# Graph mixing accumulated onto scaled own values in PSUM, inner norm and affine as two VectorE passes, rectifiers folded

**Trace summary.** One profiled execution on the slowest core, in us unless ns is written; L12 is line 12 of the kernel. 1 busy time (PEld: TensorE's weight loads), 2 busy tenths in 40 slices (PEclk: granted clock), 3 DMA queues, 4 the chain that ended last, 5 costly groups with the idle time before them and its releaser, 6 DMA issues.

```text
span 1374.2 us, 32826 instructions
## 1 busy us (share of the span) xinstructions
PE 1190.4 (87%) x9920; PEld 685.6 (50%) x9920; DVE 1210.6 (88%) x3756; ACT 811.5 (59%) x1567; POOL 958.8 (70%) x1749
## 2 busy tenths in 40 slices
PE   3555899999999999999999999999999999999984
PEld 1223555555555555555555555555555555555542
DVE  6455999999999999999999999999999999999974
ACT  2454666656656665666566556655666566656653
POOL 2244777777777777777777777777777777777763
PEclk9778999999999999999999999999999999999996
DMA  8000000000000000000000000000000000000000
GB/s 320 1 8 7 26 14 26 27 26 12 25 25 25 12 25 25 21 17 25 25 17 21 25 25 12 25 25 25 12 25 25 25 12 25 25 25 13 20 12 18
DMA packets 29562, 37.84 MB, mean 28 GB/s; under 512 B 11504, under 2 KB 28016, under 8 KB 29264
## 3 DMA queue, kind: packets, MB, share of 16 engines
q1 hardware_dynamic: 29520, 37.34, 8.4%
HBM read 24.74 MB, written 12.58 MB: 27 GB/s over the span
## 4 chain that ended last, share of the span: by engine, by line
POOL 50%; issue 26%; DVE 17%; PE 3%; ACT 3%; DVEq 1%; POOLq 1%; ACTq 0%
POOL co L410 8%; POOL cg L407 7%; POOL yg L431 5%; POOL sm L383 4%; POOL x L420 4%; POOL sm L369 4%; POOL sc L369 4%; POOL hrow L415 3%; DVE cx L1011 3%; POOL hrow L379 2%; POOL sy L369 2%; POOL s L369 2%; POOL keep L383 2%; POOL sm L401 1%; DVE sy L1094 1%
## 5 line engine op out<-in xcount | busy, mean ns | idle before, releaser
L748 PE MATMUL bank<-wg,hT 128*128 128x384 f16 x3456 | 621.6, 329 | 0.0
L748 PEld LDWEIGHTS bank<-wg,hT 128*128 128x128 f16 x3456 | 319.2, 98 | 220.3 <-issue 40.2
L431 POOL TENSOR_TENSOR yg<-y,gout 128x512 f32<-128x512 f32 x128 | 165.6, 1294 | 8.0 <-DVE y L1083 8.0
L768 PE MATMUL bank<-hv,attT 128*128 128x384 f16 x768 | 147.7, 329 | 1.9 <-DVE attT L1003 1.9
L410 POOL TENSOR_TENSOR co<-cg,lnb 128x384 f32<-128x384 f32 x128 | 139.2, 1087 | 10.0
L554 ACT ACTIVATE ex<-small,sm 128x64 f32<-128x64 f32 x128 | 39.9, 312 | 179.5 <-DVE sm L954 178.1
L547 ACT ACTIVATE hT<-turn 128x768 f16<-128x768 f16 x128 | 103.4, 808 | 70.3 <-PE turn L702 70.3
L756 PE MATMUL small<-ident,att 128*128 128x128 f16 x256 | 36.2, 223 | 124.2 <-DVE att L991 124.2
L996 DVE TENSOR_TENSOR hv<-bank,hv 128x384 f16<-128x384 f32 x256 | 140.8, 550 | 2.7 <-ACT hv L561 0.4
L369 POOL TENSOR_TENSOR sc<-sc,m_half 128x1 f32<-128x1 f32 x64 | 55.3, 865 | 123.9 <-DVE sc L1041 123.9
L407 POOL TENSOR_TENSOR cg<-cn,lnw 128x384 f32<-128x384 f32 x128 | 127.7, 998 | 6.0 <-DVE cn L1027 4.0
(11 more groups left out here) (120 smaller groups left out, 2681.1 us busy)
## 6 DMA issues: line engine op xcount, KB each, us to landing
xr<-x SPq DMA_DIRECT2D x64, 192.0 KB, 2.3
out<-res SPq DMA_DIRECT2D x64, 192.0 KB, 1.9
stage_gcn<-w_gcn SPq DMA_DIRECT2D x6, 576.0 KB, 6.7
stage_in<-w_in SPq DMA_DIRECT2D x1, 3072.0 KB, 16.1
adjr<-adj SPq DMA_DIRECT2D x64, 32.0 KB, 2.0
stage_gcn<-w_out SPq DMA_DIRECT2D x1, 1536.0 KB, 6.5
gout<-g_out SPq DMA_DIRECT2D x1, 512.0 KB, 9.9
lnw<-ln_w SPq DMA_DIRECT2D x1, 384.0 KB, 9.2
```

The costliest lines, as they stand in the source:

```text
L431: pool.tensor_tensor(yg[:, cols], y[:, cols], gout[:, cols], ALU.mult).then_inc(yg_done, 1)
L748: last = pe.matmul(bank[kind][:, 0:D], hT[layer][:, a, c, :], wg[:, layer, b, kind, c, :], start=False, stop=(n == 3 * KC - 1))
L768: last = pe.matmul(dst, attT[layer][:, kind, a, :], hv[layer][:, kind, b, :], start=(kind == UP and (a, b) == (HI, HI)), stop=(kind == LOW ...
```

**Old kernel.**

| what | value |
|---|---|
| time, median of 3 runs (lowest to highest) | 1377.11 us (1376.36 to 1377.69) |
| the profiled execution, its span | 1374.2 us |
| VectorE busy, whole span / 700 to 800 us | 88% / 93.82 of 100 us |
| TensorE matmul busy, whole span / 700 to 800 us | 87% / 92.48 of 100 us |
| GpSimd busy, whole span / 700 to 800 us | 70% / 75.62 of 100 us |
| ScalarE busy, whole span / 700 to 800 us | 59% / 61.05 of 100 us |
| granted TensorE clock, 700 to 800 us | 1.00 |
| VectorE value correction (L996), mean of one, 400 to 1200 us | 0.550 us |
| VectorE norm pass of a layer (L1027), mean of one, same stretch | 0.476 us |
| GpSimd gain and offset passes (L407, L410), mean of one, same stretch | 0.998 and 1.090 us |

**Reference program.**

```python
delta = a * adjacency_matrix
attn = delta / (jnp.sum(delta, axis=-1, keepdims=True) + 1e-10)
hl = h @ wl.T + b_l
hs = h @ ws.T + b_s
hr = h @ wr.T + b_r
ctx = einsum('bij,bjd->bid', attn * upper, hl) + diag_a[..., None] * hs + einsum('bij,bjd->bid', attn * lower, hr)
mean = ctx.mean(-1, keepdims=True)
var = ctx.var(-1, keepdims=True)
o = (ctx - mean) / jnp.sqrt(var + LN_EPS) * g + beta
return (jax.nn.relu(o), None)
```

**Modification.** Own values are scaled in place in their PSUM bank, and the mixing products accumulate onto them there; the separate sum is gone. The statistics are read from PSUM. The norm and affine are two passes on VectorE, `centre` and `rescale`, in place of one on VectorE and two on GpSimd. The rectifiers are a maximum inside `second_lo` and `residual`, which go from GpSimd to VectorE. The first norm goes from VectorE to ScalarE, with its shift from GpSimd; a small row sum goes from VectorE to GpSimd. In ScalarE's list `second_hi` comes ahead of `out_round`, directly behind `tanh`.

```diff
@@ GpSimd
+                pool.wait_ge(n0_rstd, t.count())
+                times(s0[:, 11:12], s0[:, 12:13], s0[:, 10:11]).then_inc(n0_shift, 1)
...
+                times(s[:, 21:22], s[:, 2:3], row_eps[:, :]).then_inc(small_done[layer], 1)
+                pool.tensor_tensor(s[:, 5:6], s[:, 21:22], s[:, 3:4], ALU.add).then_inc(sums_done[layer], 1)
...
-            def norm_affine(layer, t):
-            def second_lo(t):
-            def residual(t):
@@ ScalarE
+            def first_norm(t):
+                act.wait_ge(n0_shift, t.count())
+                act.activation(z0[:, :], xr[:, t.r, :], ACT.Identity, bias=s0[:, 11:12],
+                               scale=s0[:, 10:11]).then_inc(n0_z, 1)
...
-                act.activation(selfv[layer][:, :], bank[2][:, 0:D], ACT.Copy,
+                act.activation(bank[2][:, 0:D], bank[2][:, 0:D], ACT.Copy,
                                scale=sm[layer][:, 8:9]).then_inc(self_done[layer], 1)
...
                 act.activation(hrow[1][:, HI, :], co[0][:, :], ACT.Relu).then_inc(h2_hi, 1)
-                act.activation(co[0][:, :], co[0][:, :], ACT.Relu).then_inc(relu_done[0], 1)
-            def relu_out(t):
...
                 on(c, tanh, 0)
+                on(a, second_hi)
                 on(d, out_round)
-                on(a, second_hi)
@@ TensorE
                 pe.wait_ge(val_lo[layer], t.count(2))
+                pe.wait_ge(self_done[layer], t.count())
...
+                        last = pe.matmul(bank[2][:, 0:D], attT[layer][:, kind, a, :], hv[layer][:, kind, b, :],
+                                         start=False, stop=(kind == LOW and a == LO), skip_group_check=True)
...
                 on(b, transpose_att, 1)
                 on(c, project, 0)
                 on(b, mix, 1)
@@ VectorE
-            def context(layer, t):
-            def normalize(layer, t):
-            def first_norm(t):
+            def context_stats(layer, t):
                 dve.wait_ge(mixed[layer], t.count())
+                dve.bn_stats(sm[layer][:, 10:16], bank[2][:, 0:D]).then_inc(cx_stat[layer], 1)
+            def centre(layer, t):
+                dve.wait_ge(cx_stat[layer], t.count(2, 2))
+                dve.scalar_tensor_tensor(cg[layer][:, :], bank[2][:, 0:D], sm[layer][:, 16:17], lnw[:, layer, :],
+                                         ALU.subtract, ALU.mult).then_inc(cx_done[layer], 1)
+            def rescale(layer, t):
+                dve.wait_ge(cx_rstd[layer], t.count())
+                dve.scalar_tensor_tensor(co[layer][:, :], cg[layer][:, :], sm[layer][:, 20:21], lnb[:, layer, :],
+                                         ALU.mult, ALU.add).then_inc(co_done[layer], 1)
+            def second_lo(t):
+                dve.wait_ge(h2_hi, t.count())
+                dve.scalar_tensor_tensor(hrow[1][:, LO, :], co[0][:, :], 0.0, hrow[1][:, HI, :], ALU.max,
+                                         ALU.subtract).then_inc(h2_lo, 1)
+            def residual(t):
+                dve.wait_ge(co_done[1], t.count())
+                dve.scalar_tensor_tensor(x2[:, t.r, :], co[1][:, :], 0.0, xr[:, t.r, :], ALU.max,
+                                         ALU.add).then_inc(x2_done, 1)
...
                 on(b, row_reciprocal, 1)
                 on(d, out_mean)
-                on(b, attention, 1)
-                on(a, normalize, 0)
-                on(b, value_lo, 1, LOW)
-                on(b, mask_att, 1)
+                on(a, rescale, 0)
+                on(b, attention, 1)
+                on(b, value_lo, 1, LOW)
+                on(a, second_lo)
+                on(b, mask_att, 1)
                 on(d, out_max)
```

More of the change, by code:

```diff
@@ L111, in build @@
         m_half = sb("m_half", [P, 1], f32)
+        row_eps = sb("row_eps", [P, 1], f32)
         absw = sb("absw", [P, SUMS_AT[0] + IN_PIECES + OUT_PIECES], f32)
@@ L134, in build @@
         hv = [sb(f"hv{i}", [P, 2, 2, D], f16) for i in range(LAYERS)]
-        selfv = [sb(f"selfv{i}", [P, D], f32) for i in range(LAYERS)]
-        cx = [sb(f"cx{i}", [P, D], f32) for i in range(LAYERS)]
-        cn = [sb(f"cn{i}", [P, D], f32) for i in range(LAYERS)]
         cg = [sb(f"cg{i}", [P, D], f32) for i in range(LAYERS)]
@@ L198, in build @@
         wout_done = sem("wout_done")
-        n0_stat, n0_var, n0_rstd, n0_z, n0_hi, n0_lo = (sem("n0_" + s) for s in (
-            "stat", "var", "rstd", "z", "hi", "lo"))
+        n0_stat, n0_var, n0_rstd, n0_shift, n0_z, n0_hi, n0_lo = (sem("n0_" + s) for s in (
+            "stat", "var", "rstd", "shift", "z", "hi", "lo"))
         turned = per_layer("turned")
@@ L209, in build @@
         sums_done = per_layer("sums_done")
+        top_done = per_layer("top_done")
+        small_done = per_layer("small_done")
         recip_done = per_layer("recip_done")
@@ L227, in build @@
         cx_rstd = per_layer("cx_rstd")
-        cn_done = per_layer("cn_done")
-        cg_done = per_layer("cg_done")
         co_done = per_layer("co_done")
@@ L233, in build @@
         x2_done = sem("x2_done")
-        relu_done = per_layer("relu_done")
         x2_stat, x2_var, x2_rstd, zq_done, zq_amax, q_step, q_done = (sem(s) for s in (
@@ L328, in _ @@
             pool.memset(m_half[:, :], -0.5).then_inc(const_done, 1)
+            pool.memset(row_eps[:, :], ROW_EPS).then_inc(const_done, 1)
             pool.memset(ones[:, :], 1.0).then_inc(const_done, 1)
@@ L332, in _ @@
             pool.memset(mask[:, :, :], 1.0).then_inc(const_done, 1)
-            pool.wait_ge(const_done, 5)
+            pool.wait_ge(const_done, 6)
             pool.affine_select(out=ident[:, :], in_=ident[:, :], compare_op=ALU.not_equal, fill=1.0, base=0,
@@ L344, in _ @@
                                channel_multiplier=1).then_inc(const_done, 1)
-            pool.wait_ge(const_done, 9)
+            pool.wait_ge(const_done, 10)
             pool.affine_select(out=eye[:, :], in_=eye[:, :], compare_op=ALU.not_equal, fill=1.0,
@@ L373, in first_root @@
                 root(s0[:, 10:11], s0[:, 9:10]).then_inc(n0_rstd, 1)
+                pool.wait_ge(n0_rstd, t.count())
+                if t.back(1).exists():
+                    pool.wait_ge(n0_z, t.back(1).count())
+                times(s0[:, 11:12], s0[:, 12:13], s0[:, 10:11]).then_inc(n0_shift, 1)
             def first_lo(t):
@@ L387, in context_eps @@
                 s = sm[layer]
+                pool.wait_ge(em_done[layer], t.count())
+                times(s[:, 21:22], s[:, 2:3], row_eps[:, :]).then_inc(small_done[layer], 1)
+                pool.wait_ge(small_done[layer], t.count())
+                pool.tensor_tensor(s[:, 5:6], s[:, 21:22], s[:, 3:4], ALU.add).then_inc(sums_done[layer], 1)
+                pool.wait_ge(sums_done[layer], t.count())
                 pool.wait_ge(recip_done[layer], t.count())
@@ L403, in norm_root @@
                 root(s[:, 20:21], s[:, 19:20]).then_inc(cx_rstd[layer], 1)
-            def norm_affine(layer, t):
[L406 to L411, removed]
-            def second_lo(t):
-                pool.wait_ge(relu_done[0], t.count())
-                pool.tensor_tensor(hrow[1][:, LO, :], co[0][:, :], hrow[1][:, HI, :],
-                                   ALU.subtract).then_inc(h2_lo, 1)
-            def residual(t):
-                pool.wait_ge(relu_done[1], t.count())
-                pool.tensor_tensor(x2[:, t.r, :], co[1][:, :], xr[:, t.r, :], ALU.add).then_inc(x2_done, 1)
             def quant_root(t):
@@ L463, in step @@
                 on(n, first_root)
-                on(c, norm_affine, 1)
                 on(n, first_lo)
-                on(c, residual)
                 on(d, gated_gain, 0)
@@ L475, in step @@
                 on(d, out_root)
-                on(a, norm_affine, 0)
                 if t.is_first(1):
@@ L480, in step @@
                 on(d, keep_out_factor)
-                on(a, second_lo)
             def prepare(s):
@@ L488, in prepare @@
                     ffn_total(1)
-            pool.wait_ge(const_done, 12)
+            pool.wait_ge(const_done, 13)
             steps(pool, step, prepare)
@@ L534, in ffn_finish @@
                                bias=-ROUND).then_inc((win_done, wout_done)[n], 1)
+            def first_norm(t):
+                act.wait_ge(n0_shift, t.count())
+                if t.back(1).exists():
+                    act.wait_ge(n0_lo, t.back(1).count())
+                act.activation(z0[:, :], xr[:, t.r, :], ACT.Identity, bias=s0[:, 11:12],
+                               scale=s0[:, 10:11]).then_inc(n0_z, 1)
             def first_hi(t):
@@ L566, in self_value @@
                 act.wait_ge(diag_done[layer], t.count())
-                if t.back(1).exists():
-                    act.wait_ge(cx_done[layer], t.back(1).count())
-                act.activation(selfv[layer][:, :], bank[2][:, 0:D], ACT.Copy,
+                act.activation(bank[2][:, 0:D], bank[2][:, 0:D], ACT.Copy,
                                scale=sm[layer][:, 8:9]).then_inc(self_done[layer], 1)
@@ L576, in second_hi @@
```

(89 more changed lines are left out.)

**Predicted.** VectorE, busy 93.82 of 100 us, bounds the step. Work +0.7, second_hi wait +1.7, small waits +0.3, freed GpSimd -0.7 give +2.0 us a step, about +124 us over 62 steps: 1500 us, 1425 to 1550.

**Outcome.** Slower: a run takes 2.0% more time than it did.

The kernel after takes 1404.92 us (median of 4 runs, 1404.42 to 1406.36) against 1377.40 us before (median of 4): ratio 1.0205, 95% interval 1.0193 to 1.0218. It is 27.5 us slower.

The account below looks back on a forecast made before the run.

Parts of the forecast that it names:

- main cause: On VectorE, second_lo before the layer-1 masking waits for ScalarE's second_hi behind tanh: about 1.7 us standing in every step.
- the credit for the freed GpSimd: Layer-0 attention on VectorE, less stretched as GpSimd loses five large passes: up to 2 us possible, 0.7 us a step counted.
- The rest of the sum: Per step: +0.7 us VectorE work, +1.7 us wait for second_hi, +0.3 us small waits.
- 1.7 + 0.3: Added VectorE standing per step: 1.7 us for second_hi, 0.3 us small waits of statistics, aggregate and centre in sequence.
- +0.7 - 0.7: VectorE busy time per step: +0.7 us net from passes added and removed, -0.7 us from less stretched layer-0 attention.
- The added passes: Six VectorE passes of 384 columns (two centre, two rescale, second_lo, residual), 0.61 us each; net of removed passes about +0.7 us.
- 0.3 us of small waits around centre: Statistics, aggregate and centre in sequence cost another 0.3 us of small waits a step.
- five large passes leaving GpSimd: GpSimd loses five large passes, so up to 2 us of stretching of VectorE's layer-0 attention could go.
- The other side: second_hi's wait covered, layer-0 attention freed, TensorE without its 1.5 us pause: about 1290 us; faster by over 0.2%: 0.09.

**Why the prediction was right in direction and wrong in size.**

The prediction was slower, 1500 us (1425 to 1550), by a sum of +2.0 us a step; the kernel after took 1404.92 us, and a step grew by 0.62 us. Its direction and its main cost were right; one credit was far too small.

**The main cause, as forecast.** second_lo was put on VectorE between the layer-1 attention and its masking, and needs second_hi, which ScalarE does after a tanh whose projection TensorE starts only after transposing that same attention. Forecast: VectorE stands 1.7 us a step. Measured: 1.88 us a step, and TensorE's mix waits 1.55 to 1.74 us for the masking behind it. With second_lo alone moved to the end of VectorE's step, the kernel took 1291.95 us instead of 1404.92, a step 18.52 us instead of 20.37. With second_hi alone moved ahead of tanh it took 1308.77 us. This wait is why the change lost: it cost 113 us, and without it the same passes are 6.2% faster than the kernel before (ratio 0.9375, 0.9360 to 0.9391).

**The step that failed: the credit for the freed GpSimd.** The prediction saw that VectorE's layer-0 attention was stretched beside large GpSimd passes and that up to 2 us could go. It counted only 0.7 us, because two GpSimd passes that stay, first_lo (on the first norm of the next tile) and the first gain pass of the feed-forward block, "will probably run just then". Before the change the three attention passes of layer 0 ran beside three GpSimd passes, the second of which is first_lo:

```profile
716.58 1.18 POOL L410 TENSOR_TENSOR co<-cg,lnb 128x384 f32<-128x384 f32 x1
717.02 0.83 DVE L985 TENSOR_SCALAR att<-em,sm 128x128 f16<-128x128 f32 x1
...
717.73 0.91 POOL L379 TENSOR_TENSOR hrow<-z,hrow 128x384 f16<-128x384 f32 x1
717.77 0.95 DVE L988 SCALAR_TENSOR_TENSOR scr<-em,sm,eye 128x64 f32<-128x64 f32 x1
```

The third attention pass took 1.09 us. After the change the other two GpSimd passes are gone, and first_lo comes too late to meet the attention. It needs the first norm, which the change sends through a GpSimd shift to ScalarE; it began at 707.09 us, when the attention had ended at 706.96, and the gain pass at 707.96. The three passes then took 0.29, 0.28 and 0.35 us. Their means over both layers (400 to 1200 us) went from 0.562, 0.617 and 0.722 us to 0.284, 0.279 and 0.356. That is 1.96 us a step, all of it in layer 0, since layer 1 had its 0.29, 0.28 and 0.34 us already before.

It was a near miss. From 400 to 1200 us first_lo started 0.04 to 0.13 us after the attention's end in 39 of 40 steps. In the one step where it started ahead of the last attention pass, that pass took 0.99 us:

```profile
1053.74 1.02 POOL L381 TENSOR_TENSOR hrow<-z,hrow 128x384 f16<-128x384 f32 x1 [2.14 <-ACT hrow L534]
...
1053.91 0.99 DVE L972 SCALAR_TENSOR_TENSOR att<-em,sm,att 128x128 f16<-128x128 f32 x1
```

The prediction did not work out when first_lo would start on its new path.

The rest of the sum nearly held. With 1.96 in the place of 0.7 it gives +0.74 us a step, where 0.62 was measured. VectorE's account agrees: by its busy time from 400 to 1200 us it was busy 18.51 us of a step before and 17.26 after, and stood 1.24 and 3.11. It stood 1.87 us more, where the forecast had 1.7 + 0.3. Its busy time fell by 1.25 us, where the forecast had +0.7 - 0.7, nothing. TensorE, which had waited 1.5 us a step for the layer-0 attention, waited 0.3 us at most.

That GpSimd made the stretch is shown by adding load: with three GpSimd sums that nothing reads beside the layer-1 attention, passes of 0.61, 0.28 and 0.28 us took 1.30, 1.01 and 1.03 us, and the kernel 1539.25 us. The Trainium skill, page "SBUF — State Buffer", section "Who interferes with whom", says that a VectorE instruction with two SBUF inputs contends with a GpSimd instruction that reads SBUF, and that the port pair they share is an exclusive lock; the trace agrees, since the rescale pass, which reads two SBUF tensors, took 1.30 us beside a sum that had begun 0.11 us ahead of it, and 0.61 alone. A pass that read one of its tensors from PSUM (the output scaling) kept its 0.61 us beside a GpSimd gain pass in that same run, as that section of the Trainium skill has it. The first attention pass reads a single SBUF tensor and was held too, 1.01 us; the same section of the Trainium skill allows that for a two-port mode, and no run here shows in which mode it ran.

**The other terms.** The added passes were priced at 0.61 us each; they took 0.604 (centre), 0.614 (rescale), 0.558 (second_lo) and 0.553 us (residual). The 0.3 us of small waits around centre did not show: VectorE never stood before it, and its added standing, 1.87 us, is no more than the wait for second_hi. The prediction also counted five large passes leaving GpSimd; by the diff they are six (two gains, two offsets, second_lo, the residual), which did not enter its sum.

**What was left out.** The filling of the pipeline became 8.9 us shorter; the prediction took all tiles as full steps. What shortened it was not tried.

**The other side.** As the strongest way to a faster kernel the prediction named a covered wait together with an unstretched attention, for about 1290 us. That is what the kernel became once second_lo was moved: 1291.95 us.

**What to carry to other kernels.**

Before a pass is put into an engine's list, follow what it waits for back through the other engines: if the chain returns to a pass of the same step just ahead of it, everything behind it in the list stands, however free the engine is on average. Here moving one pass by a few lines was worth 113 us, eight per cent. And a VectorE pass of one shape that shows two durations in a trace is worth a look at GpSimd: what that engine gives up may come back on VectorE, even where GpSimd is far from full.

**What the runs showed of the hardware.**

In these traces the held time of a VectorE pass does not show as idle time or as a wait. It shows as a long pass: before the change, the layer-0 attention passes beside large GpSimd passes were counted as busy for 2 us a step more than they took after it, so 93.82 of 100 us was not all work. After the change VectorE was 84.56 busy with one more large pass in each step.

In a row of three GpSimd sums (1.096 us each in the mean), three large VectorE passes came through, one for each. These passes took 1.30, 1.01 and 1.03 us, which is 0.69, 0.73 and 0.75 us more than alone, though they have 384, 128 and 64 columns. So what counted there was how many passes and sums met, not the size of the passes. A tiny pass of one column per row, begun 0.05 us into the first sum, kept its 0.14 us.
